# The loop over eight attention groups, written out in a fused attention and mixture-of-experts kernel

## The diff under test

The loop is written out on all four engines, so that all eight groups are straight-line code with constant counts and addresses, and so is SyncE's loop over the weight loads. What is computed, its order on each engine, the buffers and the semaphores stay as they are.

```diff
             for i in range(1, TILES):
                 step(-1, i)
-            for i in range(TILES):
-                step(0, i)
-
-            with eng.Fori(1, KV_HEADS - 2) as g:
-                for i in range(TILES):
-                    step(g, i)
-            for g in (KV_HEADS - 2, KV_HEADS - 1):
+            for g in range(KV_HEADS):
                 for i in range(TILES):
                     step(g, i)
             for i in range(4):
...
-            reload(1)
-            with sp.Fori(2, KV_HEADS) as e:
+            for e in range(1, KV_HEADS):
                 reload(e)
```

## What the kernel has to compute

```python
def _L0_attn_ref(hidden, W_pack, W_o, conv_k, conv_v):    # NH, NKV, HD = 16, 8, 128; WINDOW = 128
    ...
    q, k = _rope(q, cos, sin), _rope(k, cos, sin)
    k, v = _causal_conv2(k, conv_k), _causal_conv2(v, conv_v)
    ...
    scores = jnp.einsum('bqhd,bkhd->bhqk', q, k) / jnp.sqrt(jnp.float32(HD))
    mask = (j <= i) & (i - j < WINDOW)
    probs = jax.nn.softmax(jnp.where(mask, scores, lowest), axis=-1)
    return jnp.einsum('bhqk,bkhd->bqhd', probs, v).reshape(b, s, NH * HD) @ W_o

def _L0_ffn_ref(x, router_w, w1, w2, w3):                 # E = 8 experts, TOP_K = 4, I = 512
    ...
    h1 = silu(einsum('th,ehi->eti', x, w1))
    h2 = silu(einsum('eti,eij->etj', h1, w2))
    return einsum('eth,te->th', einsum('etj,ejh->eth', h2, w3), gates)

xn = _layernorm(x)
x = x + _L0_attn_ref(xn, ...) + _L0_ffn_ref(xn, ...)
```

## The kernel as it stood

| | |
|---|---|
| time of the kernel, median of 3 runs | 708.38 us (707.34 to 709.43) |
| span of the profiled execution | 706.1 us |
| PE / DVE / POOL / ACT busy | 641.3 / 568.7 / 478.5 / 401.4 us |
| share of the chain that ended last: DVE, "issue", ACT, PE | 48%, 20%, 16%, 10% |
| DMA over the span | 27.03 MB, 38 GB/s |
| instruction queues q8 and q14 | 29 packets, 0.36 MB |

### Its profile

One profiled execution on the slowest core, in us unless ns is written; L12 is line 12 of the kernel. 1 busy time (PEld: TensorE's weight loads), 2 busy tenths in 40 slices (PEclk: granted clock), 3 DMA queues, 4 the chain that ended last, 5 costly groups with the idle time before them and its releaser, 6 DMA issues.

```text
span 706.1 us, 12384 instructions
## 1 busy us (share of the span) xinstructions
PE 641.3 (91%) x3704; PEld 552.8 (78%) x3704; DVE 568.7 (81%) x1089; ACT 401.4 (57%) x900; POOL 478.5 (68%) x396
## 2 busy tenths in 40 slices
PE   6899899998899988999889999899989999999976
PEld 6578787886788867788777977779778887888875
DVE  6677788888888778887888778888888888888775
ACT  3857556646557555564736656465555656655531
POOL 3676677676677668668586667667667686865643
PEclk9999999999999999999999999999999999999989
DMA  7320101001110011001110010100101000000001
GB/s 248 121 90 1 60 17 60 31 29 48 55 33 5 30 45 59 30 0 37 38 59 30 0 59 15 59 30 0 59 15 59 30 0 16 1 0 2 0 1 60
DMA packets 23165, 27.03 MB, mean 38 GB/s; under 512 B 1888, under 2 KB 16736, under 8 KB 23136
## 3 DMA queue, kind: packets, MB, share of 16 engines
q1 hardware_dynamic: 23136, 26.67, 11.2%
HBM read 25.62 MB, written 1.05 MB: 38 GB/s over the span
## 4 chain that ended last, share of the span: by engine, by line
DVE 48%; issue 20%; ACT 16%; PE 10%; DVEq 2%; POOL 1%; ACTq 1%; DMA 1%; SPq 0%; POOLq 0%
DVE st L1043 12%; DVE h_lo L1121 6%; ACT unit_sb L829 5%; DVE fenced L1025 5%; DVE pt L1103 5%; DVE unit_sb L1112 4%; ACT st L801 4%; DVE mixed L1086 3%; DVE rot L1074 3%; DVE acc L1130 2%; DVE ot_hi L1004 2%; DVE rot L1055 2%; PE h_ps L649 2%; DVEq L93 2%; ACT q_hi L788 1%
## 5 line engine op out<-in xcount | busy, mean ns | idle before, releaser
L801 ACT ACTIVATE st<-st,low 128x128 f32<-128x128 f32 x128 | 50.3, 395 | 172.3 <-DVE low L1043 172.3
L1112 DVE SCALAR_TENSOR_TENSOR unit_sb<-unit_sb,h_ps 128x512 f32<-128x512 f32 x128 | 87.5, 684 | 66.0 <-ACT unit_sb L829 66.0
L836 ACT CAST h_hi<-unit_sb 128x512 fp32r<-128x512 f32 x128 | 79.5, 621 | 71.7 <-DVE unit_sb L1112 70.2
L1267 POOL TENSOR_TENSOR h_lo<-unit_sb,h_hi 128x512 fp32r<-128x512 f32 x64 | 92.4, 1444 | 40.7 <-ACT h_hi L836 40.7
L622 PE MATMUL h_ps<-h_hi,w_hi 128*128 128x512 f32 x256 | 102.8, 401 | 12.9 <-DVE acc L1130 9.5
L1253 POOL TENSOR_TENSOR st<-st,recip 128x256 f32<-128x256 f32 x64 | 44.1, 690 | 92.0 <-DVE recip L1060 91.8
L1259 POOL TENSOR_TENSOR pt_lo<-pt,pt_hi 128x512 fp32r<-128x512 f32 (+1 forms) x62 | 77.5, 1249 | 42.4 <-ACT pt_hi L810 42.4
L623 PE MATMUL h_ps<-h_lo,w_hi 128*128 128x512 f32 x256 | 101.4, 396 | 0.0
L624 PE MATMUL h_ps<-h_hi,w_lo 128*128 128x512 f32 x256 | 101.2, 395 | 0.0
L1219 POOL TENSOR_TENSOR w_lo<-w_raw,w_hi 128x512 fp32r<-128x512 f32 x64 | 95.5, 1508 | 1.6 <-ACT w_hi L729 1.1
L1043 DVE CUSTOM_DVE_ANT_0 st<-fenced 128x128 f32<-128x128 f32 x112 | 93.1, 865 | 0.1
(11 more groups left out here) (156 smaller groups left out, 1930.0 us busy)
## 6 DMA issues: line engine op xcount, KB each, us to landing
w_raw<-in_L_ffn_w SPq DMA_DIRECT2D x16, 512.0 KB, 3.2
w_raw<-in_L_ffn_w SPq DMA_DIRECT2D x8, 1024.0 KB, 5.0
wa_raw<-in_L_attn_W_pack SPq DMA_DIRECT2D x16, 128.0 KB, 2.4
wa_raw<-in_L_attn_W_pack SPq DMA_DIRECT2D x8, 256.0 KB, 2.6
wo_raw<-in_L_attn_W_o SPq DMA_DIRECT2D x8, 256.0 KB, 2.5
acc<-in_L_attn_hidden SPq DMA_DIRECT2D x4, 256.0 KB, 3.8
out<-acc SPq DMA_DIRECT2D x8, 128.0 KB, 1.8
cos_sb<-in_cos SPq DMA_DIRECT2D x1, 512.0 KB, 5.8
```

Of the source, the lines that this page charges most:

```text
L801: last = nc.scalar.activation(s, s, ACT.Exp, bias=low[:, i % 4, h:h + 1], scale=-1.0, accum_out=total[:, i % 4, h:h + 1])
L836: nc.scalar.copy(halves_of(layer)[0][:, c, :], unit_sb[:, c % 2, :]).then_inc(hhi_done, 1)
L1112: nc.vector.scalar_tensor_tensor(unit_sb[:, c % 2, :], unit_sb[:, c % 2, :], 1.0, h_ps[c % 2][:, :], ALU.add, ALU.mult).then_inc(silu_done, 1)
L1267: nc.gpsimd.tensor_tensor(lo[:, c, :], unit_sb[:, c % 2, :], hi[:, c, :].bitcast(F32), ALU.subtract).then_inc(hlo_done[0], 1)
```

## Expected

Bound by the order of small dependent operations, mostly on DVE, not by one engine's busy time. Five passes at 1.90 + 1.52 us give 17.1 us off: 708.4 - 17.1 = 691.3 us; predicted 691 us, range 687 to 700 us.

## Timing with the edit

The edit saved 2.3% of the run time.

The changed kernel takes 691.29 us (median of 4 runs, 691.04 to 692.69), against 708.21 us for the kernel before (median of 4 runs, 707.34 to 709.43). The ratio is 0.9766, with a 95% interval of 0.9752 to 0.9781: 2.3% faster, 16.9 us by the medians. The profiled executions differ by 706.1 - 690.8 = 15.3 us.

What follows compares the result with a forecast made beforehand.

Steps and rivals of the forecast that it cites:

- The limit is the order of small dependent operations: Whole kernel: chain of waits mostly over DVE (48%) with hand-overs to ACT and PE, not one engine's busy time.
- 1.90 us for one half of a group: Step 3 to step 7: looped group 5 takes 43.34 us, written-out group 0 takes 41.44 us.
- 1.52 us for the other: Step 7 to the next group's step 3: 41.39 us in the loop, 39.87 us for written-out group 6.
- the sum: Five loop passes, each losing 1.90 + 1.52 us: 17.1 us off the path.
- The loss arises behind VectorE's register count: Step 3, looped: DVE idles 0.19 us behind `fenced` over a register count; `turn` then takes 1.78 us, written out 0.69 us.
- VectorE and GpSimd are in each other's way: Reading of the longer `turn` in step 3: the delay moves DVE's work against POOL's; no separate size.
- SyncE's loop adds nothing: Weight loads: writing out SyncE's loop gains nothing, as the loads wait for POOL to free the buffers.
- The way to a slower kernel: Longer program: one instruction wait of about 5 us in each of five groups, 716 us; slower by over 0.3%: chance 0.04.
- another rhythm: DVE and POOL align differently once all groups are written out, leaving about half the gain, 700 us; no chance of its own.

## Afterwards

### Why the prediction was right

The kernel takes 691.29 us, 2.3% less than before, and 691 us was predicted. **The main cause of the gain: on VectorE, waits whose counts came from registers let the next operation start about 0.2 us late, and behind a GpSimd operation instead of ahead of it; with constant counts it starts in time.** With VectorE's loop alone written out the kernel took 694.06 us, 95% of the gain by the ratios. With everything written out and only one pair of VectorE's counts in groups 1 to 5 taken from a register it took 703.90 us, 62% of the gain lost; in the profiled executions that is 2.6 of the 3.5 us that a pass had lost. These two counts stand between `fenced`, which masks the scores, and the operation behind it, mostly `turn`, the last addition of the rotary embedding. The rest of the loss came with the other registers, which serve counts and also some addresses, and no run split it. Nearly 0.6 us a pass of it shows in the trace before at `mixed`, the addition in the convolution, which also starts late (by 0.2 us) and then takes 1.11 us in place of 0.75 us.

- **The limit is the order of small dependent operations, mostly on VectorE.** This held. VectorE's operations are the same 1,089, and the time fell as soon as they waited less: its busy time, which includes waiting for GpSimd, is 557.8 us against 568.7 us. No matmul, transfer or counted operation was removed.
- **The price came from the kernel before itself, which held looped and written-out groups with the same work: 1.90 us for one half of a group, 1.52 us for the other, five times each, 17.1 us.** This held well. The changed kernel's groups run at 41.4 and 39.8 us a half, where 41.44 and 39.87 us had been assumed. The marks are VectorE's first output addition of each half expert. From the one in step 3 of group 0 to the one in step 7 of group 6 the trace is 546.42 - 528.77 = 17.65 us shorter (before: 101.57 to 647.99 us; after: 102.69 to 631.46 us), 0.5 us more than the sum.
- **What the sum left out are the ends.** In the profiled execution the changed kernel came to its first mark 1.1 us later, in code that the change does not touch, and took 59.3 us from the mark in step 7 of group 6 to the end, where it had taken 58.1 us. These 2.3 us are why the spans differ by 15.3 us only; the medians, 16.9 us apart, lost less. That the forecast of 17.1 us was met so closely is in part luck: the groups gave a little more than it said, and the ends took back a little more than that. At the start the granted clock of TensorE averaged 0.83 over the first 20 us, against 1.00 before, and the first weights took 6.13 us to arrive, against 5.68 us. The kernel that kept only VectorE's loop was at 1.00 there too, and those with VectorE's loop written out at 0.83 or 0.91, one profiled execution of each. In a part of the tail where TensorE has little idle time (busy 14.2 of 16 us, 14.5 of 16 us before) the granted clock averaged 0.72, against 0.82 before, between its levels of 1.2 and 2.4 GHz. No run shows whether the change brought either about.
- **The loss arises behind VectorE's register count, and `turn` is longer because VectorE and GpSimd are in each other's way.** Both halves were shown. Code without a jump but with registers took 708.97 us, as long as the loop, so the registers are the loss and the jumps are not. With GpSimd's operations replaced by fills that read nothing, `turn` took 0.68 to 0.70 us in every step, register counts or not; with the real ones it took up to 1.78 us. With the pair of register counts alone, a pass of 81.25 us was 2.6 us longer. Three late ends of `turn` (1.25, 0.71 and 1.26 us) and a longer reduction behind one of them (0.55 us) make this up, less 1.11 us that a shorter reduction gave back.
- **SyncE's loop adds nothing.** With SyncE's loop written out and registers kept on the other four engines, the kernel still took 708.97 us. The reason that was given, that its loads wait for GpSimd to free the buffers, was not tested.
- **The way to a slower kernel, an engine that waits for instructions (716 us), did not come about.** Fetched instructions doubled from 0.36 to 0.72 MB, where the prediction spoke of several times, and no group is longer for it. The 5 us that it put on one such wait came from no row and stays unmeasured. Nor did VectorE and GpSimd settle into another rhythm that would have kept half of the loss (700 us).

What the rows behind the prediction could not tell was which part of the loop costs. The looped and the written-out groups differed in registers, jumps and all four engines at once. The runs split that: VectorE's loop carried 84 to 95% of the loss, the other engines' loops the small rest, and the jumps nothing that can be measured.

The Trainium skill (SBUF — State Buffer, SBUF: two separate sides) says that VectorE and GpSimd share one pair of ports, which is not split but locked: a VectorE operation with two SBUF inputs and a GpSimd operation that reads SBUF exclude each other for the whole instruction, whichever starts first. By that rule a small delay can cost a whole GpSimd operation, and the trace agrees. `turn`, with two SBUF inputs, takes from 0.68 to 1.78 us beside GpSimd's real operations; `fenced`, one of whose inputs lies in PSUM, takes 0.67 to 0.69 us in all its 56 instances; beside GpSimd's fills `turn` takes 0.68 to 0.70 us.

### What to carry to other kernels

Where a program already runs the same work in two forms, mark the same operation in both and multiply the difference by the number of passes; here that forecast 17.1 us, the marked stretch became 17.65 us shorter, and the medians differ by 16.9 us. Look at waits with register counts between two operations of the busiest engine first: 0.2 us there moved the end of the next operation by over 1.2 us where it then fell behind one of GpSimd's, and by nothing where it had to wait anyhow. Follow such a loss one operation further before adding it up, as the one behind can lose more or give it back. Here one engine's loop could be written out without the others', for 95% of the gain.

### What the runs showed of the hardware

- A register count costs VectorE (DVE) little itself (40 ns for the arithmetic, 50 ns for the wait), but it is worked out in order: the arithmetic started 0.04 us after `fenced` had ended, and the next operation started 0.89 to 0.96 us after `fenced`'s start where it had been 0.70 to 0.72 us with constants.
- When `turn` and a GpSimd (POOL) operation that reads SBUF met in step 3, the loser was whoever came second, by 0.1 us: `turn` ahead of it took 0.69 us and POOL's operation 1.74 us; `turn` behind it took 1.75 us and POOL's 1.30 us. The reduction behind `turn` took from 0.28 to 1.39 us in the same kernel, and 0.28 to 0.29 us beside GpSimd's fills.
- With every GpSimd operation on two tiles replaced by a fill with zeros, the written-out kernel, which then leaves out part of the computation, went from 691 to 638 us and TensorE to 98% busy. The fills are shorter too (0.53 us against 1.30 us for 128x512), so no run here splits that into the sharing and GpSimd's own durations.
